# First block of a fused attention kernel: moments in two goes, sums and scores behind value products, small loads on SyncE

**Trace summary.** The page is one execution under the profiler, slowest core; times in us unless marked ns, Lnnn a source line. Parts: engine busy times, 40 slices in busy tenths (PEclk is TensorE's granted clock), DMA queues, the critical chain, the costliest instruction groups (busy, mean ns, idle before and its releaser), DMA issues. The chain is left out here.

```text
span 1936.4 us, 60209 instructions
## 1 busy us (share of the span) xinstructions
PE 1898.7 (98%) x25412; PEld 1665.4 (86%) x25412; DVE 1581.4 (82%) x3379; ACT 663.9 (34%) x1297; POOL 890.8 (46%) x979
## 2 busy tenths in 40 slices
PE   7999999999999999999999999999999999999996
PEld 6788888888888888888888888888888888888885
DVE  6887878887879888778878987878787897888786
ACT  4333333333333332333333333333332333333231
POOL 4255453455443554534554444555445545345512
PEclk9999999999999999999999999999999999999998
DMA  6333234433333432433333334323433324333222
GB/s 202 94 127 107 97 111 126 127 110 105 100 127 110 129 118 76 124 127 110 127 98 105 112 123 130 110 93 106 127 115 125 108 85 124 127 116 121 78 73 73
DMA packets 171199, 218.00 MB, mean 113 GB/s; under 512 B 24368, under 2 KB 85808, under 8 KB 170928
## 3 DMA queue, kind: packets, MB, share of 16 engines
q1 hardware_dynamic: 168528, 213.59, 35.0%
q10 hardware_dynamic: 2400, 0.55, 0.2%
HBM read 151.02 MB, written 63.04 MB: 111 GB/s over the span
## 5 line engine op out<-in xcount | busy, mean ns | idle before, releaser
L1260 POOL TENSOR_TENSOR k_sum<-k_sum,q_raw 128x512 f32<-128x512 f32 x128 | 165.2, 1290 | 556.3 <-DVE q_raw L935 556.3
L838 ACT ACTIVATE e_tmp<-ring,bias_n 128x512 f32<-128x512 f32 x256 | 176.2, 688 | 513.5 <-PE ring L654 511.2
L924 DVE TENSOR_TENSOR s_mask<-ring,causal 128x512 f32<-128x512 f32 x512 | 314.8, 676 | 0.4 <-PE ring L725 0.4
L672 PE MATMUL ring<-wv_hi,xt_hi 128*128 128x260 f32 x1024 | 299.4, 292 | 0.0
L672 PE MATMUL ring<-wv_hi,xt_lo 128*128 128x260 f32 x1024 | 289.9, 283 | 0.0
L672 PE MATMUL ring<-wv_lo,xt_hi 128*128 128x260 f32 x1024 | 289.3, 283 | 0.0
L672 PE MATMUL ring<-wo_hi,o_hi 128*128 128x260 f32 x1024 | 287.9, 282 | 1.4 <-ACT o_hi L888 1.1
L672 PE MATMUL ring<-wo_lo,o_hi 128*128 128x260 f32 x1024 | 288.6, 283 | 0.0
L672 PE MATMUL ring<-wo_hi,o_lo 128*128 128x260 f32 x1024 | 287.0, 284 | 0.0
L888 ACT ACTIVATE o_hi<-num_ps 128x512 fp32r<-128x512 f32 x128 | 76.4, 597 | 470.9 <-PE num_ps L752 470.9
L654 PE MATMUL ring<-xt_hi,wk_hi 128*128 128x512 f32 x512 | 209.1, 408 | 5.5 <-DVE xt_lo L1000 3.4
(11 more groups left out here) (140 smaller groups left out, 4061.2 us busy)
## 6 DMA issues: line engine op xcount, KB each, us to landing
x_tok<-in_x SPq DMA_DIRECT2D x128, 256.0 KB, 3.6
res<-in_x SPq DMA_DIRECT2D x128, 256.0 KB, 2.8
out<-res SPq DMA_DIRECT2D x128, 256.0 KB, 2.1
x_in<-in_x_t SPq DMA_DIRECT2D x124, 256.0 KB, 4.7
keys_turned<-k_turned SPq DMA_DIRECT2D x112, 256.0 KB, 2.0
k_tok<-keys_turned SPq DMA_DIRECT2D x448, 64.0 KB, 2.0
x_rows<-moments_rows SPq DMA_DIRECT2D x31, 512.0 KB, 3.6
k_t<-in_wk_t SPq DMA_DIRECT2D x4, 256.0 KB, 8.5
```

The source lines that it names most:

```text
L672: mm = pe.matmul(bank[:, 0:HW], rows[a](k), w[b][:, k, h, :], start=n == 0, stop=n == 3 * KD - 1)
L838: act.activation(e_tmp[:, m], bank, ACT.Relu, bias=bias_n[:, m, g:g + 1], scale=-1.0).then_inc(phi_relu.handle, 1)
L924: dve.tensor_tensor(s_mask[:, j], ring[:, st.bank(u)].rearrange("p (g t) -> p g t", g=KD), repeat(causal, KD), ALU.mult).then_inc(free[st. ...
L1260: pool.tensor_tensor(k_sum[:, g], k_sum[:, g], q_raw[:, g], ALU.mult).then_inc(prod.handle, 1)
```

**Timings so far.**

- time, median of 3: 1934.03 us (1932.66 to 1934.54)
- profiled execution's own time, and its span: 1938.17 us, 1936.4 us
- TensorE matmul busy: 1898.7 us (98%)
- VectorE busy: 1581.4 us (82%)
- GpSimd busy: 890.8 us (46%)
- ScalarE busy: 663.9 us (34%)
- TensorE busy from 0 to 10 us: 0.00 us
- TensorE busy from 10 to 22 us: 9.00 us
- TensorE busy from 22 to 50 us: 27.70 us
- TensorE busy from 50 to 70 us: 15.36 us
- TensorE busy from 70 to 110 us: 40.00 us
- granted clock from 30 to 40 us, from 40 to 50 us: 0.86, 0.97 (1.00 in the other stretches up to 110 us)

**Reference program.**

```python
x = x + attn(layernorm(x))      # q, k = elu(x W.T + b) + 1;  v = x W.T + b
# per head, over time: kv += k v^T; ksum += k; out = (q kv) / (q . ksum + 1e-6); then @ Wo.T + bo
x = x + ffn(layernorm(x))       # softmax gate over 8 experts, top 2, capacity 1.25 N / E
...
keep = counts <= cap            # an expert over its capacity
```

**Modification.**

- The first block's four tiles: statistics and their aggregation now follow each other tile by tile, and GpSimd makes the reciprocal deviations of tiles 0 to 2 in one go and of tile 3 in another, with semaphores of their own.
- The small loads (bias columns, gate, bias rows) are issued by SyncE: the columns behind the first quarters of the key and query weights, the rows behind the last. Before, ScalarE issued all of them at its start.
- In the second filling step TensorE spreads the reciprocals behind the value product of tile 2 and takes the first scores behind that of tile 3. VectorE's order follows: keys turned earlier, values of tile 1 ahead of the low part of the reciprocals, the division behind the values of tile 2, all four low parts of x and the values of tile 3 ahead of the masking.
- GpSimd normalises tiles of block 1 in the groups (0), (1, 2), (3) in place of (0, 1), (2), (3).

```diff
--- before.py
+++ after.py
@@ -310,13 +310,15 @@
                 stage, src = stage[:, :, g * P:(g + 1) * P], src[:, :, g * P:(g + 1) * P]
             sp.dma_start(stage, src).then_inc(w_load[name, g].handle, 16)
 
-    def load_biases(act):
+    def load_columns(sp):
         with nc.allow_non_contiguous_dma("a few columns of biases"):
             for dst, src in ((bias[:, 0], io["bq"]), (bias[:, 1], io["bk"]), (bo_col, io["bo"])):
-                act.dma_start(dst, src.rearrange("(k p) -> p k", p=P)).then_inc(col_load.handle, 16)
-            act.dma_start(gw, io["gate"].rearrange("(k p) e -> p k e", p=P)).then_inc(col_load.handle, 16)
+                sp.dma_start(dst, src.rearrange("(k p) -> p k", p=P)).then_inc(col_load.handle, 16)
+            sp.dma_start(gw, io["gate"].rearrange("(k p) e -> p k e", p=P)).then_inc(col_load.handle, 16)
+
+    def load_rows(sp):
         for dst, src in ((bv_row, io["bv"]), (bo_row, io["bo"])):
-            act.dma_start(dst, src.rearrange("(a d) -> a d", a=1).to_broadcast([P, D])
+            sp.dma_start(dst, src.rearrange("(a d) -> a d", a=1).to_broadcast([P, D])
                           ).then_inc(row_load.handle, 16)
 
     def split_high(act, name, g=None):
@@ -435,6 +437,7 @@
     stored = [sem(f"stored{n}", 16) for n in range(2)]
     x_stat, x_aggr, x_var, x_rstd, x_centred, x_normed = (sem("x_stat"), sem("x_aggr"), sem("x_var"),
                                                           sem("x_rstd"), sem("x_centred"), sem("x_normed"))
+    first_var, first_rstd = sem("first_var"), sem("first_rstd")
     xt_hi, xt_lo, phi_relu, phi_exp = sem("xt_hi"), sem("xt_lo"), sem("phi_relu"), sem("phi_exp")
     k_scan, k_carried, prod = sem("k_scan"), sem("k_carried"), sem("prod")
     den_rec, rden_hi, rden_parts = sem("den_rec"), sem("rden_hi"), sem("rden_parts")
@@ -530,7 +533,7 @@
 
         def spread_moments(st):
             a = st.off + 2
-            sp.wait_ge(x_rstd.handle, x_rstd.at(a + 1))
+            sp.wait_ge(x_rstd.handle, x_rstd.at(a))
             if a > 1:
                 sp.wait_ge(x_normed.handle, x_normed.at(TPB * a))
             sp.dma_start(moments_dram[a % 2], mv0[:, a % 2]).then_inc(rows_out.handle, 16)
@@ -582,7 +585,10 @@
             if not st.has("attn"):
                 load_x(st)
                 if not st.has("proj"):
-                    load_weights(sp, LOADS[:-3])
+                    load_weights(sp, LOADS[:2])
+                    load_columns(sp)
+                    load_weights(sp, LOADS[2:-3])
+                    load_rows(sp)
                     return
                 load_features(st)
                 load_weights(sp, LOADS[-3:])
@@ -798,10 +804,14 @@
                     denominators(st)
                 if not last and attn:
                     scores(st, st.off, c + 1)
-                if last and proj:
+                if last and proj and attn:
                     scores(st, st.off + 1, 0)
+                if last and not attn:
+                    spread_reciprocals(st)
                 if proj:
                     chunks(st, c, 2, 3)
+                if last and not attn:
+                    scores(st, st.off + 1, 0)
                 if c == 1 and not attn:
                     sum_gates(pe, (2, 3))
                 if attn:
@@ -810,7 +820,7 @@
                     else:
                         pe.wait_ge(o_lo.handle, o_lo.at(st.lin(TPB, st.off, c + 1)))
                     two_halves(st, "O", c, [lambda k, h=h: o_t[h][:, k, :] for h in range(2)], w_o)
-                if c == 2 and proj:
+                if c == 2 and attn and proj:
                     spread_reciprocals(st)
 
         pe.wait_ge(ident_set.handle, 1)
@@ -911,7 +921,6 @@
                 split_high(act, name, g)
             act.wait_ge(bias_set.handle, BIASES)
 
-        load_biases(act)
         split_high(act, "wk_t", 0)
         run(act, body, split_first)
         exponential(act, 5)
@@ -983,8 +992,7 @@
                 dve.tensor_tensor(q_div[:, (st.off + 1) % 2, g], bank, q_raw[:, g], ALU.mult).then_inc(free[st.bank(u)].handle, 1)
 
         def normalise_first(c):
-            if c == 0:
-                dve.wait_ge(x_rstd.handle, x_rstd.at(1))
+            dve.wait_ge(first_rstd.handle, first_rstd.at(1 if c < TPB - 1 else 2))
             dve.tensor_scalar(x_tok[:, c], x_tok[:, c], mv0[:, 0, c, 0:1], mv0[:, 0, c, 1:2],
                               ALU.subtract, ALU.mult).then_inc(x_normed.handle, 1)
 
@@ -1135,7 +1143,8 @@
         def body(st):
             attn, proj, turns = (st.has(p) for p in ALL)
             if not attn and not proj:
-                moments(st, range(TPB))
+                for c in range(TPB):
+                    moments(st, (c,))
                 for c in range(TPB):
                     normalise_first(c)
                 split_low(dve, "wk_t", 0)
@@ -1149,12 +1158,16 @@
                     split_gates(dve, "wv_t", gw.rearrange("p k (h e) -> p k h e", h=2), 0)
                 if c < 2 and attn and proj:
                     turn_keys(st.off, c + 1)
-                if last and proj:
+                if c == 2 and not attn:
+                    turn_keys(st.off + 1, 0)
+                if last and proj and attn:
                     divide(st)
                 if last and attn and proj:
                     residual_moments(st, 2)
                 if proj:
                     chunks(st, c, 0, 1)
+                if last and not attn:
+                    divide(st)
                 if c == 0 and not attn:
                     moments(st, range(TPB))
                 if last and turns:
@@ -1178,10 +1191,12 @@
                     mask_scores(st, c + 1)
                 if c == 0 and st.alone():
                     turn_keys(st.off, 2)
-                if last and proj:
+                if last and proj and attn:
                     mask_scores(st, 0)
                 if last and st.off == n_blocks - 2:
                     turn_keys(st.off + 1, 1)
+                if c == 2 and not attn:
+                    chunks(st, c, 2, 3)
                 if c == 2 and proj:
                     dve.wait_ge(rden_hi.handle, rden_hi.at(st.lin(1, st.off + 1, 1)))
                     dve.scalar_tensor_tensor(rden, rden_high.bitcast(F32), lo_rows, den,
@@ -1193,11 +1208,14 @@
                         choose(m, range(2, 6) if c == 0 else range(13, 17))
                 if last and turns:
                     split_x_low(st, 2)
-                if proj:
+                if last and not attn:
+                    split_x_low(st, 3)
+                if proj and (attn or c != 2):
                     chunks(st, c, 2, 3)
-                if last and turns:
+                if last and attn and turns:
                     split_x_low(st, 3)
                 if last and not attn:
+                    mask_scores(st, 0)
                     split_low(dve, "wo_t")
                     set_gates(dve)
                 if st.alone() and last:
@@ -1235,13 +1253,21 @@
 
     @block.gpsimd
     def _(pool):
+        def first_rstds(n, tiles):
+
+            pool.wait_ge(x_aggr.handle, x_aggr.at(tiles.stop))
+            pool.tensor_scalar(var0[:, 0, tiles], mv0[:, 0, tiles, 1], LN_EPS, None, ALU.add).then_inc(first_var.handle, 1)
+            pool.wait_ge(first_var.handle, n + 1)
+            pool.tensor_tensor(mv0[:, 0, tiles, 1], var0[:, 0, tiles], neg_half[:, tiles], ALU.pow
+                               ).then_inc(first_rstd.handle, 1)
+
         def rstds(st):
 
             a = st.off + 2
             pool.wait_ge(x_aggr.handle, x_aggr.at(st.lin(TPB, a, TPB)))
             pool.sem_inc(waited[pool.engine].handle, 1)
             pool.tensor_scalar(var0[:, a % 2], mv0[:, a % 2, :, 1], LN_EPS, None, ALU.add).then_inc(x_var.handle, 1)
-            pool.wait_ge(x_var.handle, x_var.at(st.lin(1, a, 1)))
+            pool.wait_ge(x_var.handle, x_var.at(st.lin(1, a)))
             pool.tensor_tensor(mv0[:, a % 2, :, 1], var0[:, a % 2], neg_half, ALU.pow).then_inc(x_rstd.handle, 1)
 
         def normalise(st, c):
@@ -1320,7 +1346,8 @@
         def body(st):
             attn, proj, turns = (st.has(p) for p in ALL)
             if not attn and not proj:
-                rstds(st)
+                for n, tiles in enumerate((slice(0, TPB - 1), slice(TPB - 1, TPB))):
+                    first_rstds(n, tiles)
                 return
             for c in range(TPB):
                 last = c == TPB - 1
@@ -1336,7 +1363,7 @@
                 if proj:
                     chunks(st, c, 2, 3)
                 if turns and (c == 2 or not attn and c < 2):
-                    for a in (range(TPB) if attn else ((0, 1), (2,), (3,))[c]):
+                    for a in (range(TPB) if attn else ((0,), (1, 2), (3,))[c]):
                         normalise(st, a)
                 if last and proj:
                     gate_in(st)
```

**Effect.** The edit hardly moved the run time (-0.33%).

| | before | after |
|---|---|---|
| time, median | 1934.44 us of 7 runs (1932.66 to 1939.14) | 1928.01 us of 7 runs (1926.60 to 1930.48) |
| profiled execution's own time, and its span | 1938.17 us, 1936.4 us | 1929.05 us, 1927.3 us |
| ratio, 95% interval | | 0.9967 (0.9957 to 0.9977) |

The account below looks back on a forecast made before the run. The prediction took TensorE, busy for 98% of the span, to bound the kernel. It summed 1934.0 - 2.0 (start) - 3.2 (values and scores) + 0.3 (output weights' low part) to about 1929.1 us, range 1926 to 1932.3.

Parts of the forecast that it names:

- the start: First filling step: the first projection, at 16.65 us before, was to start 2 us earlier (1 to 3).
- stays won: All steps: time TensorE wins ahead of its busy stretch from 70 to 110 us should stay won to the end.
- The wait ahead of the reciprocals: Second filling step: TensorE's 2.06 us idle before spreading the reciprocals was to be covered by a value product of 3.0 us.
- The second wait: TensorE's 2.58 us idle before the next block's first product: about 1.5 us was to stay, about 1.1 us to go.
- the strongest way to a slower kernel: VectorE's longer queue and GpSimd's later tile delay the next block's first product, clock lower: about 1938 us; slower 0.04.
- The orders' sum: Values and scores in the second filling step: both TensorE waits together were to give about 3.2 us.
- the wait for the first key weights: Start: ScalarE's wait until 11.42 us would cap the gain near 1 us unless the small loads left the front.
- The output weights' low part: Ready near 69 us either way; it was said it may cost 0.3 us.
- GpSimd's later last tile: Block 1's last tile was to end some 3 us later, still before ScalarE asks for it.
- The clock: Granted clock 0.86 from 30 to 40 us cost 1.4 us; such stretches may grow or vanish, setting most of the range.

**Why the prediction was right, and in which steps it was not.**

The forecast was 1929.1 us, a gain of about 4.9 us; 1928.01 us came. The main cause is the new order of TensorE and VectorE while the first block's values are made: two waits of TensorE, 2.06 and 2.58 us, became one of 1.28 us. With the new orders alone, moments and loads as before, the kernel took 1931.21 us beside 1934.83 us, ratio 0.9981 (0.9972 to 0.9990). The rest of what is shown comes from the start, 1.50 us in the two traces set against each other. Together the next block's first product starts 5.05 us earlier, and it stays won since TensorE is busy almost all the time behind it. The mechanism was the one forecast; that the forecast sum of 4.9 us lies so near the 5.05 us is in part luck, as the start was put 0.5 us too high, the orders 0.3 us too low, and 0.3 us was taken off for a loss that didn't come.

- The wait ahead of the reciprocals goes, as forecast: a value product stands ahead of it. VectorE's new order helps, since before it was the eviction of tile 1's values (55.69 us) that ended the wait and not the reciprocals (54.90 us); how the 2.06 us divide between the two was not tested. It only pays because the scores moved too. With the scores put back right behind the reciprocals TensorE waited 2.85 us for VectorE's division and 1.94 us ahead of the next block's first product, 4.79 us in place of 1.28 us; the one timing was 1934.79 us, with more time at the lower clock in it.
- The second wait: 1.5 us were forecast to stay, with the bank that tile 3's first values free as what ends it; 1.28 us stayed, and that bank ended it. With the masking put back ahead of the last low part it was 3.98 us. So VectorE's longer queue, named as the strongest way to a slower kernel, does set this wait, but the new order shortened it. The orders' sum, 3.2 us forecast, was 3.5 us (3.3 to 3.6 by the trace that it is set against).
- The start: the first projection was forecast 2 us earlier (1 to 3), and 1.50 us were measured. This term was mis-sized. Of it 1.2 us were put down to the statistics of tile 3 no longer being waited for, and with the moments in two goes and nothing else changed 1.47 us came. The other 0.8 us were put down to the small loads leaving the front, and beside the two goes they brought 0.03 us: they bring tile 2's aggregation forward only from 7.69 to 7.51 us (7.26 us at the earliest in four traces), and of that 0.14 us are lost again, since it was left out that GpSimd is busy with constants until 7.76 us and takes up the moments at 7.85 us. Single traces of the start differ, too: with the old start, the first projection stood at 16.65 us before and at 16.17 us in the kernel with the new orders alone, so the gain is 1.0 to 1.5 us.
- The step that failed: that the wait for the first key weights would cap the gain of the two goes near 1 us unless the small loads left the front. With the moments in two goes and the loads as they were the first projection stood at 15.18 us, 1.47 us earlier; with both at 15.15 us. The weights were used at 11.42 us in the one trace read for the forecast, and at 10.52 and 10.43 us in two others with the loads as before. One landing in one execution was taken as fixed; whether one at 11.42 us would have capped the two goes is not shown. With the moved loads alone 1.07 us came, but as a second way to the same gain.
- The output weights' low part was given 0.3 us. It ends with its gate sums at 66.5 us after, and TensorE, two projections into the next step, shows no wait for it. The term was nothing.
- GpSimd's later last tile was held to be harmless, and is: with GpSimd's old groups of tiles in the changed kernel it ends 3.7 us earlier, TensorE's wait stays 1.29 us, and the time is 1928.85 us beside 1934.84 us.
- The clock was held to set most of the range, and it does move single executions by about that much. A stretch of eight matmuls 0.43 us apart in place of 0.23 us costs 1.6 us, and eight traces had none to four of them before 72 us. Between the two traces of before and after it explains no gain: both had two ahead of the denominators (34.16 and 34.23 us from the first projection to their eviction), and neither had one from there to 72 us.

What stays open: the timings give 6.4 us, and 6.0 us for the changed kernel with GpSimd's old groups, where the traces show 5.05 us. Both intervals hold 5.05 us, so no further gain is shown. In the trace of before the steps from the second on to the last took 1.3 us longer (1767.4 us) than in that of after (1766.1 us), but the six other traces have 1766.2 to 1766.5 us, among them those of the moments in two goes alone and of the loads moved alone, which change nothing in those steps. So that belongs to the one execution of before. A candidate for more, argued and not shown, is the clock behind the waits that went. The moments in two goes alone and the loads moved alone keep the old waits, and each had a stretch at the lower level behind one of them, worth 1.4 us; before had none; and none of the three traces with the new orders whole (after, the orders alone, the old groups) had one there. If the waits bring such stretches on in some executions, their median loses that too when the waits go.

**What to carry to other kernels.**

A wait of the bounding engine is covered by work that needs nothing of what is awaited, but look one product further: here covering the wait for the reciprocals alone would have moved it to the scores, which need the division behind them. When the bounding engine has been freed of one wait, read the helper engine's queue up to what frees the next bank, and put whatever nobody waits for soon (here the masking) last. Before a shorter chain at the start is priced, look at what the engine at its end is doing anyway until then, and don't add up two remedies for the same wait. Don't build a cap on the landing time of one DMA in one trace either.

**What the runs showed of the hardware.**

The kernels with the masking moved and with the old groups are the same up to the first projection, and both start it at 15.14 us with 1.72 us of wait ahead. Yet their matmuls then run at different speeds. TensorE's timeline with the masking moved:

```profile
15.14 0.47 PE L660 MATMUL ring<-xt_hi,wk_hi 128*128 128x512 f32 x1 [1.72 <-DVE xt_lo L1002]
15.45 0.40 PE L660 MATMUL ring<-xt_lo,wk_hi 128*128 128x512 f32 x1
15.68 0.40 PE L660 MATMUL ring<-xt_hi,wk_lo 128*128 128x512 f32 x1
```

and with the old groups:

```profile
15.14 0.77 PE L660 MATMUL ring<-xt_hi,wk_hi 128*128 128x512 f32 x1 [1.72 <-DVE xt_lo L1002]
15.71 0.63 PE L660 MATMUL ring<-xt_lo,wk_hi 128*128 128x512 f32 x1
16.13 0.63 PE L660 MATMUL ring<-xt_hi,wk_lo 128*128 128x512 f32 x1
```

The starts are 0.23 us apart in the one and 0.43 us in the other, about the ratio of the two levels, 2.4 and 1.2 GHz. A second such stretch follows in the latter near 36 us, behind the small matmuls of the gate sums, and there the granted clock reads 0.63 from 36 to 40 us. Around the first stretch the granted clock reads 1.00 in spite of the slow matmuls. From the first projection to the denominators' eviction the four traces that began at the lower level (before, after, the scores ahead of tile 3's values, GpSimd's old groups) took 33.97 to 34.23 us, the four others 30.88 to 31.08 us: 3.2 us between two executions of the same work, two thirds of the gain that the traces show. So spans of single profiled executions can't be set against each other here. The waits fare better, but not to the last tenth: the 2.06 us ahead of the reciprocals were 1.61 and 1.72 us in the two other kernels with the old orders. The Trainium skill, page "TensorE: Matmul & The Clock Gate", section "What's actually happening", says that the number of matmuls at the lower level at a kernel's start differs from run to run; these traces agree, with about eight in some and none in others.

Later stretches at the lower level came behind waits of TensorE, though not behind each. With the moments in two goes alone, TensorE's row and the busy times of the stretches around it (length, then PE, PEld, DVE, ACT and POOL busy, granted clock, DMA share, GB/s) are:

```profile
50.65 0.51 PE L711 MATMUL ring<-rden,spread 32*128 32x256 f32 x8 [1.61 <-DVE gate_x L957]
```

```profile
48.00:52.00 4.00, 2.39 (x22) 2.08 (x21) 2.86 (x8) 1.46 (x3) 3.01 (x2) 0.92 0.00 0
52.00:56.00 4.00, 4.00 (x29) 3.86 (x32) 2.34 (x6) 0.20 (x1) 0.00 (x0) 0.65 0.00 0
```

The value product behind that wait ran at 0.22 us a matmul in place of 0.12 us. Between the denominators and 72 us, five traces hold waits of 1.6 us or more: such a stretch followed the wait of 1.61 us here, that of 2.59 us with the loads alone, those of 2.85 and 1.94 us with the scores ahead of tile 3's values, and that of 3.98 us with the masking moved, and before had none behind 2.06 and 2.58 us. In the three whose only wait there was 1.28 or 1.29 us there was none. What a stretch costs shows from the next block's first product to the next eviction of the denominators: 39.4 us in the five traces without one there, 40.8 to 41.0 us in the three with one.
